# Masks and second-layer biases written into PSUM by VectorE in a graph-attention and mixture-of-experts kernel

## What was changed

VectorE copies the masks of transposed scores 22, 23 and 24 from SBUF to their banks, and the second-layer bias of experts 1 to 15 of the 16 (half, expert) pairs to bank 0 or 1; TensorE's products are added to what stands there (start=False), so the three mask products, the transposes of the weights and the bias products are gone. The bias of the first pair enters with the residual on VectorE. The biases come as a DMA of 4 KB to each partition, into the memory of the first half's adjacency. Some transposes of outputs and norms stand one to three steps later in TensorE's order; the first expert's addition stands ahead of the last normalisation in VectorE's.

```diff
--- before.py
+++ after.py
@@ -90,7 +90,7 @@
         bo_bc = sb("bo_bc", [P, D], F32)
         br_bc = sb("br_bc", [P, NE], F32)
         wr_sb = sb("wr_sb", [P, NE], F32)
-        b2_sb = sb("b2_sb", [NE, D], F32)
+        b2_bc = adj_sb[:, 0:HT, :].bitcast(F32).rearrange("p t (a d) -> p (t a) d", d=D)
         w1_sb = sb("w1_sb", [P, NE, F], F32)
         w2_sb = sb("w2_sb", [P, NE, FC, D], F32)
 
@@ -153,7 +153,6 @@
         wfirst = sb("wfirst", [P, NT, NE], F32)
         wsecond = sb("wsecond", [P, NT, NE], F32)
         wexp = sb("wexp", [P, NT, NE], F32)
-        wexpT = sb("wexpT", [NE, NHALF, TOK], F32)
 
         w1_part = sb("w1_part", [P, NE, PARTS, F], F32R)
         xe = sb("xe", [P, NXE_RING, TOK], F32)
@@ -171,6 +170,7 @@
             sem(n) for n in ("wq_done", "wk_done", "wv_done", "wqT_ready", "wkT_ready", "wvT_ready", "khi_ready"))
         qhi_ready, va_const_ready, expert_no_ready, warm_ready = (
             sem(n) for n in ("qhi_ready", "va_const_ready", "expert_no_ready", "warm_ready"))
+        in_b2, y_seeded = sem("in_b2"), sem("y_seeded")
         in_adj_late, in_bias_bc = sem("in_adj_late"), sem("in_bias_bc")
         in_router, in_w1, in_w2 = sem("in_router"), [sem(f"in_w1_{e}") for e in range(NE)], [sem(f"in_w2_{e}") for e in range(NE)]
         ident_ready, pick_zero, pick_ready, pool_step = sem("ident_ready"), sem("pick_zero"), sem("pick_ready"), sem("pool_step")
@@ -189,13 +189,14 @@
         s_done, s_used = sem("s_done"), sem("s_used")
         nmax_ready, nmaxT_done, nmaxT_ready, nmax_in = sem("nmax_ready"), sem("nmaxT_done"), sem("nmaxT_ready"), sem("nmax_in")
         nmax_in_first = sem("nmax_in_first")
+        seeded = sem("seeded")
         st_done, exp_done, pv_done, o_ready = sem("st_done"), sem("exp_done"), sem("pv_done"), sem("o_ready")
         oT_done, onat_ready, onatT_done, onatT_ready, proj_done, x2_ready = (
             sem(n) for n in ("oT_done", "onat_ready", "onatT_done", "onatT_ready", "proj_done", "x2_ready"))
         vw_ready, rvw_ready, xn2_ready, xn2T_done, xn2T_ready = (
             sem(n) for n in ("vw_ready", "rvw_ready", "xn2_ready", "xn2T_done", "xn2T_ready"))
-        logits_done, gap_ready, egap_ready, wexp_ready, wexpT_done, wexpT_ready, b2_done, acc0_ready, logits_used = (
-            sem(n) for n in ("logits_done", "gap_ready", "egap_ready", "wexp_ready", "wexpT_done", "wexpT_ready", "b2_done", "acc0_ready", "logits_used"))
+        logits_done, gap_ready, egap_ready, wexp_ready, acc0_ready, logits_used = (
+            sem(n) for n in ("logits_done", "gap_ready", "egap_ready", "wexp_ready", "acc0_ready", "logits_used"))
 
         last_done, last_added = sem("last_done"), sem("last_added")
         w1hi_ready, w1part_ready, xe_ready, f1_done, hid_ready, f2_done, y_used, stored = (
@@ -212,6 +213,9 @@
         PICK_BANK = [5] + [(4, 6, 3)[n % 3] for n in range(1, H)] + [6] * (H // 2)
         pick_at = {2: H, 4: H + 1, 6: H + 2, 8: H + 3}
 
+
+        SEEDED = (22, 23, 24)
+        SEED_AFTER_MAXIMUM = {}
 
         MAXIMA_BANK = [MISC] * NU + [S_BANK[0]]
 
@@ -248,6 +252,10 @@
                 sp.dma_start(QA[MAXROW:MAXROW + PARTS, G * g + a:G * g + b, half * TOK:(half + 1) * TOK].bitcast(F32),
                              nmaxT[0:PARTS * (b - a), m, :]).then_inc(nmax_in if m else nmax_in_first, 16)
                 if b == G:
+                    if u == 1:
+                        sp.wait_ge(maskb_ready, HT)
+                        sp.dma_start(adj_sb[:, 0:HT, :].bitcast(F32).rearrange("p t n -> p (t n)"),
+                                     b2.rearrange("e d -> (e d)").partition_broadcast(P)).then_inc(in_b2, 16)
                     for e in (2 * u, 2 * u + 1):
                         sp.dma_start(w2_sb[:, e, :, :], W2[e].rearrange("(c p) d -> p c d", p=P)).then_inc(in_w2[e], 16)
 
@@ -297,7 +305,6 @@
             pool.dma_start(bo_bc[:], bo.partition_broadcast(P)).then_inc(in_bias_bc, 16)
             pool.dma_start(br_bc[:], br.partition_broadcast(P)).then_inc(in_bias_bc, 16)
             pool.dma_start(wr_sb[:], Wr).then_inc(in_router, 16)
-            pool.dma_start(b2_sb[:], b2).then_inc(in_router, 16)
             pool.wait_ge(xn1_ready, 2)
             step(pool.memset(Va[:], 0.0))
             pool.memset(Va[:, :, :, DH:DH + 1], 1.0).then_inc(va_const_ready, 1)
@@ -474,11 +481,15 @@
                 if n >= len(X_BANK):
                     pe.wait_ge(exp_done, n - len(X_BANK) + 1)
                 b = bank[X_BANK[n % len(X_BANK)]]
-                pe.matmul(b[:], identb[:], maskT[:, 2 * ip:2 * ip + 2, half * TOK:(half + 1) * TOK], start=True, stop=False)
+                if n in SEEDED:
+                    pe.wait_ge(seeded, SEEDED.index(n) + 1)
+                else:
+                    pe.matmul(b[:], identb[:], maskT[:, 2 * ip:2 * ip + 2, half * TOK:(half + 1) * TOK], start=True, stop=False)
                 for k in range(2):
                     i = 2 * ip + k
                     last = pe.matmul(b[:, k * TOK:(k + 1) * TOK], KA[:, head, i * P:(i + 1) * P],
-                                     QA[:, head, half * TOK:(half + 1) * TOK], start=False, stop=(k == 1))
+                                     QA[:, head, half * TOK:(half + 1) * TOK], start=False, stop=(k == 1),
+                                     skip_group_check=n in SEEDED)
                 last.then_inc(st_done, 1)
 
             def weighted_values(q):
@@ -530,29 +541,13 @@
                 misc_uses.append((xn2T_ready, half + 1))
 
             def route(half):
-                pe.wait_ge(in_router, 32)
+                pe.wait_ge(in_router, 16)
                 misc_free()
                 for t in range(HT):
                     last = pe.matmul(bank[MISC][:, t * NE:(t + 1) * NE], xn2T[:, half, t * P:(t + 1) * P], wr_sb[:],
                                      start=True, stop=True)
                 last.then_inc(logits_done, 1)
                 misc_uses.append((logits_used, half + 1))
-
-            def transpose_weights(half):
-                pe.wait_ge(wexp_ready, half + 1)
-                misc_free()
-                for t in range(HT):
-                    last = pe.transpose(bank[MISC][0:NE, t * P:(t + 1) * P], wexp[:, half * HT + t, :], ident[:])
-                last.then_inc(wexpT_done, 1)
-                misc_uses.append((wexpT_ready, half + 1))
-
-            def output_bias(half):
-                misc_free()
-                for t in range(HT):
-                    last = pe.matmul(bank[MISC][:, t * P:(t + 1) * P], wexpT[:, half, t * P:(t + 1) * P], b2_sb[:],
-                                     start=True, stop=True)
-                last.then_inc(b2_done, 1)
-                misc_uses.append((acc0_ready, half + 1))
 
             def hidden(n):
                 half, e, c = n // HALF_E, n % HALF_E // FC, n % FC
@@ -571,16 +566,17 @@
 
             def expert_out(n):
                 e, c, m = n % HALF_E // FC, n % FC, n // FC
-                if n < FC:
-                    pe.wait_ge(s_used, NU * NS_U)
                 if c == 0:
                     pe.wait_ge(in_w2[e], 16)
-                    if m >= 2:
-                        pe.wait_ge(y_used, m - 1)
+                    if m == 0:
+                        pe.wait_ge(nmaxT_ready, len(maxima_of))
+                        pe.wait_ge(s_used, NU * NS_U)
+                    else:
+                        pe.wait_ge(y_seeded, m)
                 pe.wait_ge(hid_ready, n + 1)
                 for t in range(HT):
                     last = pe.matmul(bank[S_BANK[m % 2]][:, t * P:(t + 1) * P], hid[:, n % NH_RING, t * P:(t + 1) * P],
-                                     w2_sb[:, e, c, :], start=(c == 0 and t == 0), stop=(c == FC - 1 and t == HT - 1),
+                                     w2_sb[:, e, c, :], start=(m == 0 and c == 0 and t == 0), stop=(c == FC - 1 and t == HT - 1),
                                      skip_group_check=True)
                 last.then_inc(f2_done, 1)
 
@@ -664,9 +660,9 @@
                     transpose_normalised(0)
                 if n == 22:
                     project(0)
-                if n == 26:
+                if n == 27:
                     transpose_xn2(0)
-                if n == 28:
+                if n == 29:
                     route(0)
                 if n % G == 1 and n >= G + 1:
                     weighted_values(n // G - 1)
@@ -679,14 +675,10 @@
 
                 if n == 1:
                     weighted_values(NU * NIP - 1)
-                if n == 2:
+                if n == 3:
                     transpose_output(2)
-                if n == 5:
+                if n == 8:
                     transpose_output(3)
-                if n == 7:
-                    transpose_weights(0)
-                if n == 9:
-                    output_bias(0)
                 if n == 12:
                     transpose_normalised(1)
                 if n == 14:
@@ -695,19 +687,15 @@
                     transpose_xn2(1)
                 if n == 22:
```

(79 more changed lines are left out.)

## The computation

```python
def gnn(h_target, h_neigh, adjacency, edge_types, ...):
    ...
    msg = h_neigh[None, :, :] + E[edge_types]
    q = (h_target @ Wq.T + bq).reshape(Bt, H, DH)
    k = (msg @ Wk.T + bk).reshape(Bt, Bn, H, DH)
    v = (msg @ Wv.T + bv).reshape(Bt, Bn, H, DH)
    scores = jnp.einsum('bhd,bnhd->bhn', q, k) / np.sqrt(DH).astype(np.float32)
    mask = adjacency[:, None, :] == 0
    scores = jnp.where(mask, jnp.float32(-1000000000.0), scores)
    attn = jax.nn.softmax(scores, axis=-1)
    attn = jnp.where(mask, jnp.float32(0.0), attn)
    out = jnp.einsum('bhn,bnhd->bhd', attn, v).reshape(Bt, d)
    return out @ Wo.T + bo

def ffn(x, Wr, br, ln_g, ln_b, W1, b1, W2, b2):
    ...
    xn = (xt - mu) * jax.lax.rsqrt(var + LN_EPS)
    xe = xn[None, :, :] * ln_g[:, None, :] + ln_b[:, None, :]
    h = jax.nn.gelu(jnp.einsum('end,edh->enh', xe, W1) + b1[:, None, :], approximate=False)
    y = jnp.einsum('enh,ehd->end', h, W2) + b2[:, None, :]
    y_tok = jnp.transpose(y, (1, 0, 2))
    sel = jnp.take_along_axis(y_tok, top_idx[:, :, None], axis=1)
    out = (weights[:, :, None] * sel).sum(axis=1)

x = x + gnn(layernorm(x), ...)
x = x + ffn(layernorm(x), ...)
```

## Baseline

| | |
|---|---|
| median of 3 runs | 115.94 us (115.83 to 116.28) |
| profiled execution, its time / its span | 116.45 us / 114.6 us |
| mean granted clock of TensorE | 0.985 |
| busy over the span | PE 107.6, DVE 74.9, ACT 74.1, POOL 29.1 us |
| 45.4 to 58.5 us: PE, DVE, ACT busy | 13.03, 8.31, 9.92 of 13.1 us |
| 58.5 to 86 us: PE, DVE, ACT busy | 27.40, 20.37, 17.32 of 27.5 us |
| 86 to 110 us: PE, DVE, ACT busy | 24.00, 11.01, 14.22 of 24 us |
| L909, maximum over 512 columns by DVE | 32, mean 690 ns |
| L477, mask product of a transposed score | 32, mean 403 ns |
| SPq L248, issue of the negated maxima's DMA | at 26.59 us for unit 1, at 37.36 us for unit 2 |

### Profiler output for the unedited kernel

The page is one execution under the profiler, slowest core; times in us unless marked ns, Lnnn a source line. Parts: engine busy times, 40 slices in busy tenths (PEclk is TensorE's granted clock), DMA queues, the critical chain, the costliest instruction groups (busy, mean ns, idle before and its releaser), DMA issues.

```text
span 114.6 us, 2414 instructions
## 1 busy us (share of the span) xinstructions
PE 107.6 (94%) x836; PEld 88.4 (77%) x836; DVE 74.9 (65%) x260; ACT 74.1 (65%) x157; POOL 29.1 (25%) x42
## 2 busy tenths in 40 slices
PE   5867999799999999999999999999999999999991
PEld 2434757467666667767799999999899999999991
DVE  5887799884376793258959577959966455662231
ACT  1437999575799588586897576556446565655630
POOL 5438970373041240040235047202000000000000
PEclk9999999976999999999999999999999999999999
DMA  2888893500500230600000000000000100000001
GB/s 45 230 285 215 176 373 137 170 21 23 163 3 0 84 108 0 181 5 6 0 0 0 0 6 3 0 0 0 6 0 3 46 6 0 0 0 0 0 6 46
DMA packets 8953, 6.71 MB, mean 59 GB/s; under 512 B 1046, under 2 KB 7374, under 8 KB 8942
## 3 DMA queue, kind: packets, MB, share of 16 engines
q1 hardware_dynamic: 7838, 5.96, 16.6%
q0 software_dynamic: 160, 0.14, 1.7%
q10 hardware_dynamic: 944, 0.46, 1.4%
HBM read 6.20 MB, written 0.26 MB: 56 GB/s over the span
## 4 chain that ended last, share of the span: by engine, by line
PE 83%; DVE 6%; DMA 3%; ACT 2%; issue 1%; SPq 1%; POOL 1%; DVEq 0%; ACTq 0%
PE bank L582 23%; PE bank L568 8%; PE bank L440 7%; PE bank L570 7%; PE bank L569 7%; PE bank L477 6%; PE bank L480 6%; PE bank L495 6%; DMA cols<-in_L_gnn_E_dram 3%; DVE junk L909 3%; PE bank L419 2%; PE bank L709 2%; PE bank L552 1%; PE bank L380 1%; PE bank L395 1%
## 5 line engine op out<-in xcount | busy, mean ns | idle before, releaser
L817 ACT ACTIVATE PT<-bank,cols 128x256 f32<-128x256 f32 x64 | 30.1, 476 | 19.0 <-PE bank L570 19.0
L582 PE MATMUL bank<-w_sb,PT 128*128 128x128 f32 x240 | 36.5, 275 | 0.0
L582 PEld LDWEIGHTS bank<-w_sb,PT 128*128 128x128 f32 x240 | 31.8, 191 | 0.0
L909 DVE CUSTOM_DVE_ANT_0 junk<-bank,maskb 128x512 bf16<-128x512 f32 x32 | 21.7, 690 | 7.0 <-PE bank L440 6.9
L568 PE MATMUL bank<-xe_part,w_part 128*128 128x256 f32 x64 | 23.3, 364 | 0.0
L768 ACT ACTIVATE PT<-bank 128x512 f32<-128x512 f32 x32 | 18.1, 595 | 4.5 <-PE bank L480 4.0
L1028 DVE SCALAR_TENSOR_TENSOR acc<-bank,wexp,acc 128x128 f32<-128x128 f32 x32 | 9.8, 345 | 14.8 <-PE bank L582 14.0
L480 PE MATMUL bank<-QA,KA 66*128 66x256 f32 x64 | 19.0, 390 | 0.0
L570 PE MATMUL bank<-xe_part,w_part 128*128 128x256 f32 x64 | 18.0, 282 | 0.0
L569 PE MATMUL bank<-xe_part,w_part 128*128 128x256 f32 x64 | 18.0, 282 | 0.0
L322 POOL TENSOR_TENSOR w_part<-w_sb,w_part 128x512 fp32r<-128x512 f32 x8 | 10.3, 1293 | 21.8 <-ACT w_part L776 21.8
(11 more groups left out here) (139 smaller groups left out, 135.4 us busy)
## 6 DMA issues: line engine op xcount, KB each, us to landing
w_sb<-in_L_ffn_W_dram SPq DMA_DIRECT2D x16, 256.0 KB, 5.1
adj_sb<-in_adj_dram SPq DMA_DIRECT2D x2, 512.0 KB, 5.6
hn_sb<-in_L_gnn_h_neigh_dram ACTq DMA_DIRECT2D x1, 256.0 KB, 3.9
x_sb<-in_x_dram SPq DMA_DIRECT2D x1, 128.0 KB, 3.1
x_sb<-in_x_dram ACTq DMA_DIRECT2D x1, 128.0 KB, 4.0
out_dram<-acc SPq DMA_DIRECT2D x1, 128.0 KB, 1.8
out_dram<-acc SPq DMA_DIRECT2D x2, 64.0 KB, 1.5
bv_bc<-in_L_gnn_bv_dram POOLq DMA_DIRECT2D x1, 64.0 KB, 4.1
```

Source lines behind the costliest of these rows:

```text
L582: last = pe.matmul(bank[S_BANK[m % 2]][:, t * P:(t + 1) * P], hid[:, n % NH_RING, t * P:(t + 1) * P], w2_sb[:, e, c, :], start=(c == 0 and ...
L817: act.activation(hid[:, n % NH_RING, :], bank[X_BANK[(NU * NX_U + n) % len(X_BANK)]][:, 0:TOK], ACT.Gelu, bias=cols[:, C_B1 + n % HALF_E:C ...
L909: dve.tensor_tensor_reduce(out=junk[:, n % 2, :], in0=bank[S_BANK[n % 2]][:], in1=maskb[:, unit[u][0] * HT + t, :], scale=1.0, scalar=-3e3 ...
```

## Measured

The edit saved 2.7% of the run time.

The kernel after took 112.62 us (median of 4 runs, 112.50 to 113.45), the kernel before 115.88 us in the same comparison: a ratio of 0.9731, 95% interval 0.9676 to 0.9786, so 3.3 us faster. Single executions of either kernel are now and then over a microsecond longer because TensorE is granted half its clock for some microseconds of them; the medians keep most of that out, but the profiled execution of before is such a one.

What follows compares the result with a forecast made beforehand. From 40 us on TensorE was taken to bound the kernel, so its removed queue work counts: 0.5 us (score stage) + 2.4 us (expert stage) = 2.9 us off 115.94, giving 113.1 us, range 112.5 to 114.2.

Steps and rivals of the forecast that it cites:

- The forecast gain of TensorE's queue: Score and expert stages: work removed from TensorE's queue saves 0.5 + 2.4 = 2.9 us of 115.94.
- the reason given for VectorE's copies costing nothing: Expert stage: each bias copy is due one whole expert, 3.2 us, after the addition freeing its bank, so no wait.
- The expert stage: Transposed weights and bias products gone: 1.07 us per half, plus 0.29 us waiting for weights in the second; 2.4 us.
- The masks and the moved transposes: Score stage: three masks leave TensorE, 0.7 us, of which 0.4 to 0.6 us is kept.
- Each mask: Score stage: a mask is half of a transposed score's 0.47 us, about 0.23 us.
- this wait and its cure: Norms' transposes: TensorE arrives sooner, rows no earlier, where it already waited 0.27 us; one score later makes up 0.47.
- The transposes of an output: One output transpose leaves a stretch where TensorE waited for ScalarE; counted within the 0.4 to 0.6 us kept of 0.7.
- VectorE's added work: Four score-stage copies need 2.2 us of a 2.54 us wait; 14 expert-stage bias copies, about 0.4 us each, cause no wait.
- The strongest case against the forecast: VectorE falls behind at the second half's norms and routing; bank waits put over 3 us into TensorE's queue: 116.3 us.
- the sum of 2.9: Whole kernel: 0.5 us from the score stage plus 2.4 us from the expert stage, off 115.94 us.

## Review

### Why the prediction was right

The change made the kernel faster by the length of TensorE's work that it took away, and by little else: at full clock 2.86 us from trace to trace, of which 2.40 are the transposes of the weights and the bias products in the expert stage, and 0.46 the rest. The forecast was 2.9 us, for 113.1 us; measured were 112.62 us, 0.12 us inside the low end of the range, and a gain of 3.3. The forecast gain of TensorE's queue was right in sum; the first of the three masks was sized too large in it, and the reason given for VectorE's copies costing nothing was wrong in the crowded stretch.

**The expert stage was sized at 2.4 us: it gave 2.40.** From the fifth expert chunk to the last pair's first product it took 52.05 us before and 49.65 after. With only the masks changed, and the biases left with TensorE, it took 52.06.

**The masks and the moved transposes were sized at 0.4 to 0.6 us net: they gave 0.46.** Here the parts differ from the forecast's. Each mask was taken as half of a score's 0.47 us, three as 0.7 us; measured were 0.58 us for three. The second and third brought what was forecast: scores 23 and 24 took 1.04 us together with their mask products (47.65 to 48.69 in the trace of before) and 0.59 without (46.53 to 47.12), 0.22 to 0.23 each. The term that was too large is the first mask's: from score 22, with the projection's products behind it, to score 23 it took 0.80 us with the mask product and 0.67 without, so that mask brought 0.13. Why it brought less, no run shows. The masks and the place of the norms' transpose count only together: with the masks copied but the transpose in its old place, the first expert chunk came 0.12 us sooner than before (7.92 against 8.04 us after score 22), with the transpose moved but the masks left to TensorE 0.13 sooner (7.91), with both 0.60 (7.44). The transpose needs VectorE's normalised rows, which come only 0.12 us sooner after score 22 (3.98 us instead of 4.10 to the transpose that waits for them); TensorE, being faster, waits for them 0.68 us in the old place, 0.21 us one score later. The prediction saw this wait and its cure.

**The transposes of an output, moved out of a stretch in which TensorE waits for ScalarE, were to cost something: they cost 0.14 us.** From the first to the fifth expert chunk it takes 3.34 us instead of 3.20; with the transposes at their old places it took 3.19 again.

**VectorE's added work was to be off the path: it is.** With the copies of all 15 biases left out, and VectorE busy for 77.1 us instead of 82.6, the kernel took 112.69 us, and TensorE's distances were the same to 0.02 us. The reason given, that each copy is due one whole expert (3.2 us) after the addition that frees its bank, fails where VectorE is crowded, though, as the addition itself comes late there. VectorE is busy for 15.85 of the 17.3 us from 66.7 to 84.0 us, and falls behind. The timeline of the kernel after, the copy for the eighth pair and the weight load of the first product that needs it:

```profile
80.45 0.43 DVE L1017 COPY bank<-adj_sb 128x256 f32<-128x256 f32 x1
...
81.04 0.42 PEld L578 LDWEIGHTS bank<-w_sb,PT 128*128 128x128 f32 x3
```

The copy ends at 80.88 us, 0.16 us ahead of the load. The strongest case against the forecast, a VectorE that falls behind in just this stretch, was that near to costing something.

**The 0.4 us beyond the forecast are not seen in TensorE's work.** The forecast started from a median of before of 115.94 us, and the gain was measured against 115.88. In later comparisons, executions of before at a clock of 1.0 throughout have a median of 115.4 us (16 of them); six with some microseconds at half clock (a mean of 0.985) took 1.0 to 2.1 us more (116.4 to 117.6 us). The base of 115.9 us stands 0.5 us above that median at full clock. The clocks of those first executions of before are not on record, and 115.59 to 116.28 us lies inside the spread at full clock too (115.03 to 116.37), so whether the 0.4 us are such stretches or scatter stays open. From a base of 115.4 us the sum of 2.9 would have given 112.5 us. From the base that was taken, the result lay near the end of the range, and that it stayed inside was in part luck. The profiled execution of before had the stretch, which the granted clock from 24 to 28 us tells (0.61 and 0.54 as the means of two stretches of 2 us, so for the most part the lower of its two levels, 1.2 and 2.4 GHz), and so the two profiles stand 3.9 us apart in their spans, 1.40 of them from this stretch; the profile after had a slower start, 0.41 us to the first score, which gives some of it back. The clock was no trait of the kernel before: a second trace of the kernel after had 0.70 and 0.50 in the same place, and lost 1.31 us.

### What to carry to other kernels

Where one engine is busy for 94% of the span, price a change by the distances between its starts with and without the piece, and take only what leaves its queue; other engines' added work is free as long as their last piece comes ahead of the first that needs it, which must be looked up where they are most crowded, not on average. A piece that gets faster ahead of a wait for a slower chain brings little by itself (here 0.12 us, and 0.60 with the second step): move the wait back in the queue along with it. Compare two traces by distances between like instructions, after a look at the granted clock of each stretch, and not by their spans.

### What the runs showed of the hardware

**The granted clock fell in some executions and not in others, after nearly the same work.** In the kernel before, in the kernel after, and in the run with the masks alone, TensorE did nearly the same up to 24 us (busy for 1.46 to 1.56 us of the 2 us before it), and the clock then fell to its half level in some executions and not in others. In one more execution of the kernel before, TensorE had waited 2.63 us for a DMA up to 20.88 us, and the half level then lasted some 17 us. The Trainium skill, in "TensorE: Matmul & The Clock Gate", Part 1, says that a gate withholds clock pulses according to how busy TensorE has lately been; the falls behind a stretch with gaps, and the long one behind the longest wait, agree with that, but nearly the same gaps ended both ways, so what decides between them stays open.

**A VectorE subtraction took 1.55 us beside one of GpSimd's.** The subtraction that takes 0.42 us elsewhere took 1.55 us beside a GpSimd subtraction in the kernel after:

```profile
59.99 1.28 POOL L329 TENSOR_TENSOR w_part<-w_sb,w_part 128x512 fp32r<-128x512 f32 x1 [1.09 <-ACT w_part L764]
60.01 1.55 DVE L998 TENSOR_TENSOR xe_part<-xe,xe_part 128x256 fp32r<-128x256 f32 x1
```

The Trainium skill, in "SBUF — State Buffer", "Who interferes with whom", says that a VectorE instruction with two inputs from SBUF contends with a GpSimd instruction that reads SBUF, over ports that one of them locks for itself. These rows agree: 1.55 us is 0.42 plus 1.13 of the 1.28. It is not what made VectorE late where a copy came so near its product: from 66.7 to 84.0 us all six of these subtractions took 0.42 to 0.43 us.

**What a copy to PSUM took, and what it needs.** 256 columns of float32 took 0.42 to 0.43 us, 512 columns from bfloat16 0.68 us, and three in a row 1.87. TensorE added its products to the copied values. The Trainium skill, in "PSUM — Partial Sum Buffer", "The four PSUM rules", says that a product without the start flag adds to what VectorE wrote only where the element's mark is set, as it is after an earlier product wrote that element, and that VectorE's writes neither set nor clear the mark; in this kernel the elements that a copy goes to have always had products before. No run here shows what happens without.
